# A three-part decoder layer on eight cores: key copies on Pool, two low parts on VectorE, and other orders

**Profile.** How to read it: one execution, slowest core, us unless ns; L and a number is a source line. 1 busy time by engine, 2 the same in 40 slices (tenths; PEclk the granted TensorE clock), 3 DMA queues, 4 the chain that set the end, 5 groups by cost and what they waited for, 6 DMA issues and landing times.

```text
span 176.8 us, 3084 instructions; the slowest of 8 cores (170.7 to 176.8 us)
## 1 busy us (share of the span) xinstructions
PE 162.3 (92%) x1116; PEld 131.5 (74%) x1116; DVE 115.4 (65%) x238; ACT 114.0 (64%) x201; POOL 63.5 (36%) x72
## 2 busy tenths in 40 slices
PE   7599999999999979892799999999999999979991
PEld 7499999878999958671578997888875666537660
DVE  0389889997226899925245269766883592797931
ACT  4457764744674757529604899978959267898920
POOL 2834007433330764600011348386225161128300
PEclk9999999999999999999789999999999999999999
DMA  5999999899999999999993686699999000300003
GB/s 79 242 267 331 329 325 306 259 242 272 288 300 307 332 161 202 235 398 238 217 380 147 176 283 206 226 281 327 259 282 323 17 0 11 111 0 0 4 7 97
DMA packets 12671, 37.43 MB, mean 212 GB/s; under 512 B 2040, under 2 KB 3712, under 8 KB 12544
## 3 DMA queue, kind: packets, MB, share of 16 engines
q1 hardware_dynamic: 12624, 37.23, 73.4%
q10 hardware_dynamic: 32, 0.00, 0.0%
HBM read 34.43 MB, written 0.47 MB: 197 GB/s over the span
## 4 chain that ended last, share of the span: by engine, by line
PE 66%; DMA 15%; DVE 8%; SPq 4%; ACT 3%; issue 2%; DVEq 0%
DMA w_raw<-in_w_split 11%; PE psum L72 10%; PE psum L73 10%; PE psum L74 10%; PE psum L1360 5%; PE psum L1347 5%; PE psum L1304 4%; PE psum L1470 4%; PE psum L1326 4%; PE psum L1385 4%; SPq L459 3%; DMA ctx_raw<-in_ctx_t 3%; PE psum L1330 3%; PE psum L1463 2%; PE psum L1451 1%
## 5 line engine op out<-in xcount | busy, mean ns | idle before, releaser
L626 ACT ACTIVATE w_hi<-w_raw 128x1024 fp32r<-128x1024 f32 (+1 forms) x18 | 18.5, 1036 | 18.2 <-DMA w_raw<-in_w_split 18.1
L817 DVE TENSOR_TENSOR w_lo<-w_raw,w_hi 128x1024 fp32r<-128x1024 f32 x14 | 18.9, 1353 | 8.9 <-ACT w_hi L626 8.9
L953 DVE TENSOR_REDUCE small<-psum 112x1 f32<-112x750 f32 x16 | 14.9, 936 | 7.1 <-PE psum L1330 7.1
L564 POOL TENSOR_SCALAR f_raw<-f_raw,wq_inv 128x1024 f32<-128x1024 f32 x12 | 13.5, 1134 | 14.9 <-DMA f_raw<-in_w_ffn 9.9
L72 PE MATMUL psum<-xt_hi,w_hi 128*128 128x224 f32 x64 | 17.8, 279 | 0.0
L73 PE MATMUL psum<-xt_lo,w_hi 128*128 128x224 f32 x64 | 17.6, 275 | 0.0
L74 PE MATMUL psum<-xt_hi,w_lo 128*128 128x224 f32 x64 | 17.5, 274 | 0.0
L677 ACT ACTIVATE f_raw<-f_raw 128x1024 f32<-128x1024 f32 x16 | 16.7, 1047 | 0.0
L722 ACT ACTIVATE prob<-psum,small 112x750 f32<-112x750 f32 x16 | 14.2, 885 | 3.7 <-DVE small L953 3.5
L681 ACT ACTIVATE w_q<-f_raw,magic 128x1024 bf16<-128x1024 f32 x12 | 13.6, 1145 | 0.0
L1347 PE MATMUL psum<-idn,prob 112*125 112x112 f32 x96 | 13.2, 274 | 0.1
(11 more groups left out here) (175 smaller groups left out, 424.7 us busy)
## 6 DMA issues: line engine op xcount, KB each, us to landing
f_raw<-in_w_ffn SPq DMA_DIRECT2D x28, 512.0 KB, 12.8
w_raw<-in_w_split SPq DMA_DIRECT2D x19, 512.0 KB, 9.0
w_raw<-in_w_ffn SPq DMA_DIRECT2D x4, 512.0 KB, 11.1
tab<-in_xpos SPq DMA_DIRECT2D x2, 896.0 KB, 10.8
k_o<-k_e SPq DMA_DIRECT2D x8, 187.5 KB, 13.5
dmat<-pw_scr SPq DMA_DIRECT2D x1, 1127.0 KB, 11.2
wq_f<-in_w_split SPq DMA_DIRECT2D x2, 512.0 KB, 23.7
w_raw<-in_w_split SPq DMA_DIRECT2D x6, 128.0 KB, 5.5
```

The lines of the kernel that those rows point to most:

```text
L564: pool.tensor_scalar(piece, piece, wq_inv[:, i // NF:i // NF + 1], MAGIC, ALU.mult, ALU.add).then_inc(wf_round_pool, 1)
L626: act.activation(flat(w_hi, n), flat(w_raw, n), ACT.Copy).then_inc(w_hi_done, 1)
L817: dve.tensor_tensor(flat(w_lo, n), flat(w_raw, n), raw(flat(w_hi, n)), ALU.subtract).then_inc(w_lo_dve, 1)
L953: dve.tensor_reduce(negmax[:, t, h:h + 1], score_row(u), AX.X, ALU.max, negate=True).then_inc(max_done, 1)
```

**Timings so far.**

| what | value |
|---|---|
| time, median of 3 (range) | 178.53 us (176.57 to 179.01) |
| time of the profiled execution, and its span | 178.73 us, 176.8 us |
| spans of cores 0 to 7 | 175.0, 170.8, 171.4, 170.7, 171.9, 176.8, 174.7, 172.6 us |
| busy on core 5: TensorE, VectorE, ScalarE, Pool | 162.3, 115.4, 114.0, 63.5 us |
| DMA: moved, mean rate | 37.43 MB, 212 GB/s |
| TensorE's longest waits on core 5 | 5.0 us for `g_lo` (two waits), 1.9 us for `w_lo` (two), 1.2 us for `nrm` (one) |
| 74 to 90 us on core 5: TensorE busy, granted clock | 11.42 us, 0.89 |
| 74 to 90 us on core 1: TensorE busy, granted clock | 15.33 us, 1.00 |

**Reference program.**

```python
# x (8, 224, 512), ctx (8, 750, 384); 8 heads everywhere
x = x + retention(layernorm(x))          # qkv 512/512/1024, xpos, decay, group norm, silu gate, projection
x = x + cross_attention(layernorm(x), ctx)
x = x + ffn(layernorm(x, gamma, beta))   # 8-bit activations, ternary weights, hidden 2048

def retention(h):
    q, k, v, gate = h @ w_q, h @ w_k, h @ w_v, silu(h @ w_gated)
    out = (rotate(q) @ rotate(k).T * scale * decay_mask) @ v
    return (gate * head_norm(out)) @ w_proj

def cross_attention(h, ctx):
    q, k, v = h @ Wq, ctx @ Wk, ctx @ Wv
    return softmax(q @ k.T / 8) @ v @ Wo + bo
```

**Modification.** The twelve DMAs of the key copies go; Pool makes the same copies with three instructions of 64 x 3000 elements, one before the third rotation product, one after the fourth, and one between the low parts 13 and 15. The low parts of pieces 17 and 18 move from Pool to VectorE, and the places of steps 16 to 19 and of the normalisation in the orders of ScalarE and VectorE shift. On TensorE the turned heads 2 and 3 come after two of the first half's four chunks of the projection rather than after all four. In the FFN, the rounding of the turned tokens is in two halves, each waited for by itself; three other waits move (Pool's wait ahead of `f_quant(8)`, the waits for `f_vec` of the token's column and of the GELU), and `r_low` of tile 1 goes one place ahead.

```diff
--- before.py
+++ after.py
@@ -59,7 +59,7 @@
 Q_ORDER = tuple(range(16))
 Q_ON_POOL = (0, 1, 2, 3, 4, 5, 11, 12, 6, 7, 13, 14, 8, 9, 10, 15)
 assert sorted(Q_ON_POOL) == sorted(Q_ORDER)
-LO_ON_POOL = (13, 15, 17, 18)
+LO_ON_POOL = (13, 15)
 PT_SLOTS, PROB_SLOTS = 4, 3
 SPLIT = [n for n, p in enumerate(PIECES) if p[0] not in ("wk", "wq", "wo")]
 
@@ -453,10 +453,6 @@
                     load_ffn(n - FIRST["wp"] + 3)
 
 
-            for half in (slice(0, DK), slice(DK, 2 * DK)):
-                sp.wait_ge(k_lo_done, 2 * KC)
-                for c in range(KC):
-                    sp.dma_start(raw(k_o[half, c, :]), raw(k_e[DK:2 * DK, c, :])).then_inc(k_turn, 16)
             load_ffn(NF - 2)
             load_piece(FIRST["wq"] - 1)
             for n in (NF - 1, NF):
@@ -464,9 +460,6 @@
             sp.wait_ge(s_mul, H)
             for n in range(FIRST["wq"], FIRST["wo"]):
                 load_piece(n)
-            sp.wait_ge(k_turn, 32 * KC)
-            for c in range(KC):
-                sp.dma_start(raw(k_e[DK:2 * DK, c, :]), raw(k_e[0:DK, c, :])).then_inc(k_dup, 16)
             for n in range(NF + 1, 2 * NF):
                 load_ffn(n)
             sp.wait_ge(y_full, NT)
@@ -530,16 +523,28 @@
             pool.wait_ge(b1_split, 1)
             pool.tensor_tensor(b1_s[:, 1, :], b1_c[:, :], raw(b1_s[:, 0, :]), ALU.subtract).then_inc(b1_split, 1)
 
+            def odd_keys(rows, n):
+                pool.wait_ge(k_lo_done, 2 * KC)
+                pool.wait_ge(qk_cos_done, 2 * n + 2)
+                pool.tensor_copy(k_o[rows, :, :], raw(k_e[DK:2 * DK, :, :])).then_inc(k_turn, 1)
+                pool.wait_ge(k_turn, n + 1)
+
             for u in range(4):
+                if u == 2:
+                    odd_keys(slice(0, DK), 0)
                 pool.wait_ge(tab_in[u // 2], 16)
                 pool.wait_ge(qk_raw_done, u + 1)
                 if u >= 2:
                     pool.wait_ge(qk_rot, u - 1)
                 table = tab[:, 2 * (u // 2), 2 * (u % 2):2 * (u % 2) + 2, :].rearrange("p c t -> p (c t)")
                 pool.tensor_tensor(qk_cos[:, u % 2, :], qk_raw[:, u % 2, :], table, ALU.mult).then_inc(qk_cos_done, 1)
+            odd_keys(slice(DK, 2 * DK), 1)
             pool.wait_ge(qk_rot, 4)
             pool.memset(raw(q_z[:, :, :, :]), 0.0)
             w_split_lo(13)
+            pool.wait_ge(w_lo_pool, 1)
+            pool.tensor_copy(k_e[DK:2 * DK, :, :], raw(k_e[0:DK, :, :])).then_inc(k_dup, 1)
+            pool.wait_ge(k_dup, 1)
             w_split_lo(15)
             for g in range(2):
                 pool.wait_ge(gn_var, 8 * g + 8)
@@ -547,7 +552,6 @@
                 pool.tensor_scalar(gn_ve[:, g], gn_mv[:, g, :, :, 1], EPS, None, ALU.add).then_inc(root_in, 1)
                 pool.wait_ge(root_in, g + 2)
                 pool.tensor_tensor(gn_rs[:, g], gn_ve[:, g], mhalf[:TT, 0:8].rearrange("p (t h) -> p t h", t=2), ALU.pow).then_inc(gn_rstd, 1)
-                w_split_lo(17 + g)
 
             for t in range(NT):
                 pool.wait_ge(b_var, t + 1)
@@ -591,7 +595,7 @@
                 pool.tensor_tensor(cs[:, t, 18:19], cs[:, t, 16:17], mhalf[:TT, 0:1], ALU.pow).then_inc(f_rstd[t], 1)
 
             token_root(0)
-            pool.wait_ge(f_vec[0], 3)
+            pool.wait_ge(on_f, 3)
             f_quant(8)
             f_quant(9)
             f_quant(10)
@@ -699,8 +703,8 @@
             in_order((w, 3), (k_split, 6), (w, 4), (w, 5), (k_split, 7), (w, 6), (qk_copy, 0), (w, 7), (qk_copy, 1), (w, 8),
                      (qk_copy, 2), (w, 9), (qk_copy, 3), (w, 10), (v_copy, 0), (w, 11), (v_copy, 1), (v_copy, 2), (v_copy, 3),
                      (w, 12), (silu, 0), (w, 13), (silu, 1), (f, 0), (f, 1), (silu, 2), (w, 14), (w, 15), (f, 2), (w, 16), (silu, 3), (w, 17), (f, 3),
-                     (normalise, 0), (bv_copy, 0), (w, 18), (f, 4), (bv_copy, 1),
-                     (g_split, 0), (g_split, 1), (f, 5), (bv_copy, 2), (normalise, 1), (w, 19), (bv_copy, 3), (table, ACT.Exp), (f, 6), (g_split, 2), (g_split, 3),
+                     (w, 18), (normalise, 0), (bv_copy, 0), (f, 4), (bv_copy, 1),
+                     (g_split, 0), (g_split, 1), (f, 5), (normalise, 1), (bv_copy, 2), (w, 19), (bv_copy, 3), (table, ACT.Exp), (f, 6), (g_split, 2), (g_split, 3),
                      (f, 7), (f, 8))
 
 
@@ -751,11 +755,12 @@
 
             def x_quant(t):
                 act.wait_ge(f_xt_full, t + 1)
-                act.activation(xq_t[:, :, t * TT:(t + 1) * TT], P[:, 6 + t, 0:KC * TT].rearrange("p (c n) -> p c n", c=KC), ACT.Identity, bias=magic[:, 1:2]).then_inc(f_xt, 1)
+                for part in (slice(0, KC // 2), slice(KC // 2, KC)):
+                    act.activation(xq_t[:, part, t * TT:(t + 1) * TT], P[:, 6 + t, 0:KC * TT].rearrange("p (c n) -> p c n", c=KC)[:, part, :], ACT.Identity, bias=magic[:, 1:2]).then_inc(f_xt, 1)
 
             def r_column(t):
                 act.wait_ge(rr_zero, 2)
-                act.wait_ge(f_vec[t], 7)
+                act.wait_ge(f_vec[t], 6)
                 act.activation(rx[:, t, 0:65:32], cs[:, t, 23:24].broadcast_to([TT, 3]), ACT.Copy, scale=wq_inv[:TT, 0:1]).then_inc(f_rx, 1)
 
             def r_row(t):
@@ -764,6 +769,8 @@
 
             def gelu(t, n):
                 act.wait_ge(f_h_full, NH * t + n + 1)
+                if n == 0:
+                    act.wait_ge(f_vec[t], 7)
                 act.activation(h_g[:, t, h_cols(n)], P[:TT, H_BANK[t][n], :], ACT.Gelu, scale=cs[:, t, 24:25]).then_inc(f_gelu, 1)
 
             def h_round(t, n):
@@ -920,9 +927,9 @@
             in_order((s_decay, 0), (s_decay, 1), (s_decay, 2), (s_decay, 3), (s_decay, 4), (s_decay, 5),
                      (head_stats, 0), (head_stats, 1), (head_stats, 2), (head_stats, 3))
             head_vars(0)
-            in_order((w, 14), (s_decay, 6), (s_decay, 7))
-            in_order((normalise, 0), (head_stats, 4), (head_stats, 5), (head_stats, 6), (head_stats, 7), (head_vars, 1), (w, 16), (g_gate, 0), (g_gate, 1),
-                     (g_split, 0), (g_split, 1), (normalise, 1), (w, 19), (g_gate, 2), (g_gate, 3), (g_split, 2), (g_split, 3))
+            in_order((w, 14), (s_decay, 6), (s_decay, 7), (w, 16))
+            in_order((normalise, 0), (head_stats, 4), (head_stats, 5), (head_stats, 6), (head_stats, 7), (head_vars, 1), (w, 17), (g_gate, 0), (g_gate, 1),
+                     (g_split, 0), (g_split, 1), (normalise, 1), (w, 18), (g_gate, 2), (g_gate, 3), (w, 19), (g_split, 2), (g_split, 3))
 
 
             def y_sum(t):
@@ -1098,7 +1105,7 @@
             in_order((pt_copy, 12), (x2_stats, 0), (x2_var, 0), (x2_shift_var, 0), (row_max, 15), (pt_copy, 13), (x2_shift, 0), (x2_scale, 0),
                      (pt_copy, 14), (sums_inverse, 1), (pt_copy, 15), (x_max, 0), (x_step, 0), (x_inverse, 0), (x_gain, 0), (on_norm, 1), (on_last, 1),
                      (r_low, 0), (x2_stats, 1), (x2_var, 1), (x2_shift_var, 1), (x2_shift, 1), (x2_scale, 1), (x_max, 1), (x_step, 1),
-                     (x_inverse, 1), (x_round, 1), (x_gain, 1), (hidden_max, 0, 0), (hidden_max, 0, 1), (hidden_max, 0, 2), (hidden_max, 0, 3), (r_low, 1))
+                     (x_inverse, 1), (x_round, 1), (x_gain, 1), (hidden_max, 0, 0), (hidden_max, 0, 1), (hidden_max, 0, 2), (r_low, 1), (hidden_max, 0, 3))
             hidden_scale(0)
             h_round(0, 0)
             hidden_max(1, 0)
@@ -1266,9 +1273,11 @@
                 pe.wait_ge(f_abs, NF * (k + 1))
                 pe.matmul(sums_at(k), ones[:, :], w_part[:, k * NF:(k + 1) * NF], start=True, stop=True).then_inc(wf_tot, 1)
 
-            def projection(half, t):
+            def projection(half, t, chunks=range(H)):
                 tile = slice(t * TT, (t + 1) * TT)
                 for c in range(half * H // 2, (half + 1) * H // 2):
+                    if c not in chunks:
+                        continue
                     hi, lo, n = weight("wp", c // 2)
                     if t == 0 and c % 2 == 0:
                         pe.wait_ge(g_lo_done, c // 2 + 1)
@@ -1279,9 +1288,10 @@
                 elif t == 1:
                     m.then_inc(y_half, 1)
 
-            projection(0, 0)
+            projection(0, 0, (0, 1))
             turned_heads(2)
             turned_heads(3)
+            projection(0, 0, (2, 3))
             projection(0, 1)
             projection(1, 0)
             weight_sums(0)
@@ -1386,7 +1396,7 @@
                 if KC - 1 in pairs:
                     m.then_inc(z_full, 1)
 
-            pe.wait_ge(k_dup, 16 * KC)
+            pe.wait_ge(k_dup, 1)
             cross_scores(0)
             cross_scores(1)
             queries(1, (2, 3))
@@ -1444,10 +1454,11 @@
             def hidden(t, n):
                 tile = slice(t * TT, (t + 1) * TT)
                 if n == 0:
-                    pe.wait_ge(f_xt, NT if t else 1)
                     pe.wait_ge(wf_q, max(quantised(i)[1] for i in range(NF)))
                 out_ = P[:TT, H_BANK[t][n], :]
```

(2 more changed lines are left out.)

**Estimate beforehand.** TensorE was taken to bound the kernel between 50 and 101 us. Terms of minus 5.5, 1.2, 0.3 and plus 0.5 us, with core 1's limit, led to a slowest span about 171.5, plus 1.9: 173.3 us, range 170.8 to 176.0.

**Effect.** The edit saved 3.4% of the run time.

The changed kernel takes 171.69 us (median of six, 171.23 to 172.54) against 178.25 us of the kernel before (six, 176.57 to 179.68); the ratio is 0.9655 with a 95% interval of 0.9598 to 0.9711. The profiled execution took 171.71 us with spans of 168.1 to 169.8 us; before, the spans lay between 170.7 and 176.8 us. So the slowest core gained 7.0 us, and cores 1 and 3 gained 1.3 and 1.7 us.

The account below looks back on a forecast made before the run.

Parts of the forecast that it names:

- The weight piece behind the eight copies: Projection's second part: without the copies in SyncE's queue, its weight piece is issued 6 us and lands 8 us earlier.
- The hole and the clock: Before the projection's second part: TensorE's 4.36 us wait and some 2 us of lost clock nearly vanish, minus 5.5 us.
- The low parts off Pool: VectorE's g_lo steps and TensorE's wait for the normalised heads shorten without Pool's subtraction beside them, minus 1.2 us.
- Pool's copies, 3.9 us each: Three added Pool copies; the first pushes the third rotation product back by about 1 us, counted as plus 0.5 us.
- The tail's orders: Changed orders in the tail of the kernel give perhaps minus 0.3 us.
- Core 1 would gain about 1 us: Whole span of core 1, which never had the hole: gains only about 1 us from 170.8 us.
- The late core: End of the kernel: a late core may end some 2 us behind core 1, making a slowest span of about 171.5.
- the forecast's 1.9 us between span and time: Whole kernel: the measured time lies 1.9 us over the slowest span.
- The case for no gain: Between 30 and 45 us: Pool's copies stop VectorE 2.6 us or more each; 5 us come back, time 178 us.

**Why the forecast of 173.3 us held, and where its steps missed.**

The time came out at 171.69 us, inside the range of 170.8 to 176.0 us. The main cause of the gain lies between the first retention scores and the first y (the output of retention), where TensorE had two kinds of waits: for a weight piece that landed late behind DMA copies, and for small VectorE steps that Pool's subtractions had stopped. In the changed kernel nearly nothing of either is left: on the slowest core TensorE's waits there fell from 6.2 to 0.4 us. The stretch itself fell from 41.2 to 33.3 us on that core. 5.3 us of this are the late piece and the lower clock behind the wait: with only the copies moved to Pool, and equally with the same DMAs issued behind the piece, every core took 35.9 to 36.0 us. The other 2.6 us came with the two low parts on VectorE and the orders around them. With these two low parts put back on Pool and all new orders kept, the kernel took 174.88 us against 170.51 us for the changed kernel on the same chip; what the low parts bring without the new orders was not run.

Where the slowest core seldom had the hole (TensorE's long wait for the late piece, 4.36 us at its longest), neither part paid much by itself. On such a chip the ratio to the kernel before was 0.9957 with the copies alone, 0.9982 with everything but the copies, and 0.9802 with both and Pool's copies at later times. Taking out the copies leaves the waits for the heads (1.1 us) and for `g_lo` (1.3 us) on every core. Taking out those waits leaves a piece that lands up to 20 us after its issue, with the normalised heads, in their new order, waiting behind one more late piece (3.3 us on one core). On the chip of the first result, where the hole was on the slowest core, the whole change gave 0.9655 and its parts were not run. An estimate from its spans is that the copies alone would have given 3.4 to 4.6 of the 6.6 us: the slowest core, at 176.8 us, would have come down to the 171.9 us of the latest core without the hole, plus the 0.3 to 1.5 us that Pool's copies cost before the scores.

Step by step:

- **The weight piece behind the eight copies would be asked for 6 us earlier and land 8 us earlier.** The first half is wrong. It was issued at 61.41 us instead of 59.80 us, because SyncE waits for the ring slot until TensorE has finished the fourth gate product. In the kernel before, that product's last passes began at 59.21 us, so the copies' 5.94 us in SyncE's queue had cost the piece's issue 0.6 us at most. Counted from the first scores the issue came after 11.2 us before, and after 10.9 us both in the changed kernel and with the DMAs behind the piece. What changed is the time from issue to landing, 20.1 to 8.0 us, and the piece landed 10.5 us earlier. With the same eight DMAs behind it, it landed in 5.1 to 8.8 us. The Trainium skill, "DMA: Bandwidth & Descriptors", section "Queues, rings and completion order", says that each DMA engine consumes a queue's descriptors in ring order; the runs agree, as what stood ahead of the piece set its landing and what stood behind did not.
- **The hole and the clock, minus 5.5 us on the slowest core.** Right: 41.2 to 35.9 us is 5.3 us, of which 3.7 us are wait (5.0 us for `g_lo` against 1.3 us without the hole) and 1.6 us are left for the lower clock. The wait went back to the weight piece, as was said. The path had slack that the forecast did not name: where the piece landed by 76.3 us, on four cores, the stretch was 35.9 us and nothing was lost.
- **The low parts off Pool, minus 1.2 us.** The mechanism was right and the term too small. The stretch on cores without a hole fell from 35.9 to 32.7 to 33.5 us, 2.4 to 3.2 us. The forecast took half the visible waits; the waits for the heads and for `g_lo` went nearly whole (1.1 and 1.3 us before on core 1, 0.6 and none after), and each wait had cost more than the idle time that the view counts: from the start of one TensorE pass to the start of the next, the three waits on core 1 took 3.1 us more than passes without a wait do, where the view counts 2.4 us.
- **Pool's copies, 3.9 us each, plus 0.5 us.** One took 2.90 us, and the cost was mis-sized the other way. From TensorE's turning of the normalised input to the first scores the kernel before took 29.8 us on every core, and so did the kernel with everything but Pool's copies, on the four cores with a clock of 1.00. The changed kernel lost 1.5 us there on core 1, 1.0 us on core 0 and 0.3 us on core 5, and 1.0 to 2.0 us on another chip. On core 1 it waits 1.2 us for a low part there. What later copies would gain at this clock was not settled.
- **The tail's orders, minus 0.3 us.** From the first y to the end it was 0.9 us on core 1 and 1.0 us on core 5. It comes from the orders and not from the copies: this part took 86.6 to 86.9 us with the copies alone changed and 85.7 to 85.9 us with everything but the copies. TensorE's waits for `r_x` (0.4 us), `rr` (0.4 us) and `xq_t` (0.2 us) are gone. Two VectorE steps on the way to cross attention's outputs, the copy into `r_x` and the product into `o_f`, took 0.94 and 1.01 us on core 5 while Pool worked on FFN pieces from 143.06 us on; with Pool's wait moved behind that product they take 0.43 and 0.50 us. Which of the new waits brings how much was not run.
- **Core 1 would gain about 1 us, and a late core would end some 2 us behind it, so the slowest span would be about 171.5 us.** Core 1 gained 1.3 us, but by luck as much as by the sum: 2.4 us in the stretch and 0.9 us in the tail, less 1.5 us for Pool's copies and 0.5 us of later start, where the first three had each been put at half or less. The late core is the step that missed most in the time: all spans lay within 1.7 us (168.1 to 169.8 us), and the slowest was 0.3 us behind core 1's 169.5 us. That is why the time came out 1.6 us below the forecast; the forecast's 1.9 us between span and time was right.
- **The case for no gain, Pool's copies stopping VectorE by 2.6 us or more each.** They did stop it: two additions of 0.62 us took 3.10 and 3.13 us. But TensorE had enough finished low parts ahead of it to wait at most 1.2 us for one (1.6 us on another chip) rather than 5. The stop is the same one that made the low parts on Pool so dear at 62 to 74 us, where TensorE had nothing ahead.

The Trainium skill, "SBUF — State Buffer", section "SBUF: two separate sides", calls the ports that VectorE and Pool share an exclusive lock for the whole instruction, taken among others by a VectorE operation with two SBUF inputs against a Pool one that reads SBUF. The traces agree in kind and size: 0.15 us became 2.40 us beside a Pool instruction of 2.56 us, and 0.62 us became 3.10 us beside one of 2.90 us.

**What to carry to other kernels.**

A late transfer has two times, its issue and its landing, and each has its own cause; read which wait released the issue before blaming the queue ahead of it, and look at what was already in the DMA engines for the rest. Work given to Pool can hold a VectorE step that also works from SBUF for the rest of Pool's instruction, however small that step is (0.15 us became 2.40 us), so put it where TensorE has finished inputs ahead of it, and not ahead of a small step that releases others. When one part of a change shows nothing alone, look for a second wait just behind the first, and for whether the slowest core has the first one at all: on one chip 0.4% and 0.2% alone were 2.0% together.

**What the runs showed of the hardware that was not expected.**

- A VectorE instruction on 112 x 8 elements took 2.40 us beside a Pool subtraction and 0.15 us without it, so its own size says nothing of what it can cost.
- The DMA engines showed an occupied share of 1.05 at 187 GB/s while SBUF-to-SBUF copies were among their work, and 1.01 at 327 GB/s in the same window without them.
- The granted clock fell after some short idle times and not after others. With the two low parts back on Pool it averaged 0.86 over the 12 us around one wait of 2.3 us on four cores, and 1.00 around a wait of 2.3 us on three others. With everything but the copies changed, core 4 waited 3.3 and 3.2 us and was granted 1.00 from 60 to 90 us.
- Of three chips, one granted 0.91 to 0.95 from 0 to 50 us on four to eight of its cores, though TensorE was busy for all of 25 to 50 us, and the two others granted 1.00.
